# A graph network's two attentions: destination rows of the outer two lanes by one-hot products instead of gathers

## The chip, the core and the metric

The kernel runs on one core of a Trainium2 chip. The metric is the device time of one execution in microseconds. Five engines take part: TensorE (matrix products and transposes, into PSUM), VectorE, ScalarE, GpSimd (here it issues the gathers) and SyncE (it issues loads). Each engine runs its own list of instructions in order, and engines wait for each other by semaphores.

## The reference

100,000 nodes of 128 features and 50,000 edges, sorted by destination, pass through four layers. The change touches the two attention layers, the second and the third.

```python
def _L1_gnn_ref(x, edge_attr, edge_index, Wq, Wk, We, Wv, Wo, bo, ...):
    ...
    score = K[src_idx] * Q[dst_idx] * (1.0 / np.sqrt(D_HEAD)) * E
    score = jnp.exp(jnp.clip(jnp.sum(score, axis=-1, keepdims=True), -5.0, 5.0))
    msg = V[src_idx] * score
    wV = jax.ops.segment_sum(msg, dst_idx, num_segments=N)
    Z = jax.ops.segment_sum(score, dst_idx, num_segments=N)
    h_attn = (wV / (Z + 1e-06)).reshape(N, D_MODEL)
    ...

def _L2_gnn_ref(x, edge_index, ...):
    ...
    dot = jnp.sum(K[src] * Q[dst], axis=-1, keepdims=True) / np.sqrt(D).astype(np.float32)
    score = jnp.exp(jnp.clip(dot, -5.0, 5.0))
    msg = V[src] * score
    wV = jax.ops.segment_sum(msg, dst, num_segments=n)
    Z = jax.ops.segment_sum(score, dst, num_segments=n)
    h_out = (wV / (Z + 1e-06)).reshape(n, H * D)
```

K, Q and V are 128x128 products of the node rows, in eight heads of 16. For each edge the kernel needs the node row of its source (for K and V) and of its destination (for Q).

## The kernel before, in words

Nodes are cut into 131 spans of 768 (`SPAN`, six tiles of 128). A plan at the start (`plan_slots`) finds for each span a window of 512 edges that holds all edges with their destination in it, and lays the window out as four lanes of 128 edges. As edges are sorted by destination, a lane's destinations lie in a known part of the span (`WINDOWS`): lane 0 in its tiles 0 and 1, lanes 1 and 2 in wider parts, lane 3 in tiles 4 and 5. The plan fails over to another program (`general`) when that doesn't hold.

Both attentions (`attention1_spans`, L2888, and `attention2_spans`, L3280) take the spans in order. One span goes through these steps:

1. SyncE loads 8 columns of row numbers (`idx_load`), GpSimd issues eight gathers of 128 rows (`edges_fetch`, `gather`, L611): four lanes of source rows, four of destination rows. Six slots (`SLOTS`) let it run ahead; it waits for the destination rows of the span six back to be turned.
2. TensorE turns the four source tiles into one PSUM bank (`edges_turn_src`, L2741), ScalarE copies them to SBUF (`edges_copy_src`, L2794), TensorE turns the four destination tiles into the same bank (`edges_turn_dst`, L2749), ScalarE copies those (`edges_copy_dst`, L2799).
3. TensorE projects to K, V and Q (`edges_project`, L2762 to L2769), ScalarE copies Q (`edges_copy_query`, L2807).
4. VectorE multiplies, sums per head and clips (`edges_dot`, L2831 to L2851), ScalarE takes the exponential (`edges_score`, L2816), VectorE weighs the values (`edges_weigh`, L2860).
5. VectorE makes one-hot tiles of the lanes' destinations (`edges_mark`, L2373, four compares of 256 and 384 columns), TensorE sums messages by node with them (`edges_sum`, L2784), VectorE divides (`nodes_weigh`, `nodes_invert`, `nodes_mean`).
6. Attention 1 then multiplies by another matrix, adds the own rows and stores. Attention 2 adds the own rows, normalises (ScalarE, L3398 and L3403, three tiles each), turns the result (L3377) and stores three tables.

What sets each engine's order is `walk`: it is given a list of (lag, step) pairs, and at time t runs, in the order of the list, each step for span t - lag. Steps of one list stand in line behind each other, and a step that waits holds all behind it. The loop is unrolled six times.

The PSUM bank for turned rows, the bank pair for K and V and the one for Q are single: the projection of a span waits until the messages of the span before are weighed.

## Time and profile before

| | |
|---|---|
| median of 3 runs | 7820.76 us (7805.39 to 7821.87) |
| the profiled execution | 7815.83 us, its span from first to last instruction 7813.6 us |
| busy share of the span | PE 73%, DVE 64%, POOL 53%, ACT 51% |
| DMA | 1592.33 MB, mean 204 GB/s |
| mean granted TensorE clock | 0.890 of 2.4 GHz |

In the rows, PE is TensorE's products, PEld its weight loads, DVE is VectorE, ACT ScalarE, POOL GpSimd, SP SyncE; a q behind the name is the engine's sequencer, which issues DMAs. Times are from the start of the span. Attention 1 runs from about 1950 to 3300 us, attention 2 from about 4565 to 5950. The granted clock is what TensorE was given: 1.0 is 2.4 GHz, 0.5 is 1.2 GHz. In a row of the chain, the number in brackets is how long the engine sat idle before the instruction and what ended that.

### The profile page before, as it was taken

The page shows a single profiled execution, that of the slowest core. Times are in us where ns is not written, and L with a number is a line of the kernel's source. Part 1 is how long each engine was busy: PE and PEld are TensorE (multiplying, and loading weights), DVE is VectorE, ACT ScalarE, POOL GpSimd, SP SyncE. Part 2 cuts the span into 40 slices and gives each one's busy share as a digit, 9 for nine tenths or more (in the row PEclk, how much of TensorE's full clock was granted, in tenths as well). Part 3 has the DMA queues.
Part 4 walks back from the last instruction along what each step waited for, and adds up shares of the span by engine and source line. Part 5 has one row for each costly group of instructions (what it writes and reads, how often), then busy time and mean ns, then how long its engine had stood idle before and what let it go on. Part 6 is the DMA issues. An engine that isn't in the chain of part 4 may idle for free. (4 is left out here: it accounts for less than half of the span.)

```text
span 7813.6 us, 129548 instructions
## 1 busy us (share of the span) xinstructions
PE 5671.0 (73%) x31653; PEld 4304.4 (55%) x31653; DVE 5021.6 (64%) x16749; ACT 3967.0 (51%) x8951; POOL 4129.7 (53%) x3964
## 2 busy tenths in 40 slices
PE   0038887887788888799963358888886666666688
PEld 0027666665677777655542246666664444444576
DVE  5865558999566666666666657777774444444566
ACT  4974545666333333334459955555554333333466
POOL 1027776776777777500000047777774888888100
PEclk7569999999999999999975579999998888888899
DMA  5876668999444444366679956666664444443899
GB/s 154 245 219 208 207 205 283 338 336 297 121 130 129 133 129 130 114 221 226 226 280 389 389 205 205 205 205 205 201 201 135 73 71 71 71 71 64 291 396 375
DMA packets 1064803, 1592.33 MB, mean 204 GB/s; under 512 B 217603, under 2 KB 669511, under 8 KB 1064562
## 3 DMA queue, kind: packets, MB, share of 16 engines
q1 hardware_dynamic: 762194, 971.51, 37.9%
q0 software_dynamic: 170464, 259.07, 15.0%
q10 hardware_dynamic: 132048, 360.64, 12.1%
q8 instruction: 39, 0.64, 0.0%
q14 instruction: 58, 0.48, 0.0%
HBM read 892.10 MB, written 696.62 MB: 203 GB/s over the span
## 5 line engine op out<-in xcount | busy, mean ns | idle before, releaser
L611 POOL DMA_INDIRECT f_l_rows<-f_h,f_l_end x2096 | 2015.1, 961 | 1967.3 <-DMA f_l_end<-kept_idx 1328.9
L611 POOL DMA_INDIRECT f_gcn_rows<-f_table,f_gcn_end x1048 | 1056.1, 1008 | 787.8 <-DMA f_gcn_end<-kept_idx 476.7
L2634 PE MATMUL f_gcn_total<-f_gcn_hot,f_gcn_rows 128*128 128x256 f32 (+1 forms) x2096 | 638.3, 448 | 233.0 <-DVE f_gcn_hot L2373 120.4
L604 POOL DMA_INDIRECT f_sum<-f_l_edges_sums,f_l_edges_target x392 | 626.9, 1599 | 147.6 <-issue 117.7
L2784 PE MATMUL f_l_sums<-f_l_message,f_l_hot 128*128 128x136 f32 x5240 | 660.7, 282 | 7.1 <-DVE f_l_hot L2373 5.8
L2784 PEld LDWEIGHTS f_l_sums<-f_l_message,f_l_hot 128*128 128x128 f32 x5240 | 636.0, 193 | 8.4 <-issue 8.1
L2634 PEld LDWEIGHTS f_gcn_total<-f_gcn_hot,f_gcn_rows 128*128 128x128 f32 x2096 | 380.9, 191 | 443.0 <-issue 129.4
L2583 DVE SCALAR_TENSOR_TENSOR f_gcn_y<-f_gcn_product,kept_dis,const_rows 128x128 f32<-128x128 f32 x1572 | 429.0, 341 | 292.5 <-PE f_gcn_product L2646 288.7
L2764 PE MATMUL f_l_kv<-const_matrices,f_l_rows_T 128*128 128x256 f32 x2096 | 567.6, 405 | 2.1 <-ACT f_l_rows_T L2799 2.1
L2807 ACT ACTIVATE f_l_query<-f_l_q 128x512 f32<-128x512 f32 x262 | 156.4, 597 | 753.6 <-PE f_l_q L2769 753.6
L2660 ACT ACTIVATE f_gcn_acc_T<-f_gcn_total 128x768 f32<-128x768 f32 x262 | 212.3, 810 | 619.3 <-PE f_gcn_total L2634 619.3
L3503 DVE TENSOR_TENSOR f_l_edges_soft<-f_l_edges_positive,f_l_edges_sp_tail 128x512 f32<-128x512 f32 x98 | 67.9, 693 | 703.3 <-ACT f_l_edges_sp_tail L1781 703.3
L611 POOL DMA_INDIRECT f_l_edges_rows<-f_h,f_l_edges_end x392 | 408.1, 1041 | 190.4 <-issue 115.5
L3176 ACT ACTIVATE f_ffn_hidden<-f_ffn_up,const_columns 128x384 f32<-128x384 f32 x524 | 275.4, 576 | 411.8 <-PE f_ffn_up L3150 411.8
L2831 DVE TENSOR_TENSOR f_l_terms<-f_l_kv,f_l_query 128x512 f32<-128x512 f32 x262 | 181.1, 691 | 450.6 <-ACT f_l_query L2807 397.0
L3251 PE MATMUL f_add_turned<-const_identity,f_add_scaled 128*128 128x128 f32 x786 | 201.8, 430 | 338.8 <-ACT f_add_scaled L3232 338.8
L2764 PEld LDWEIGHTS f_l_kv<-const_matrices,f_l_rows_T 128*128 128x128 f32 x2096 | 378.8, 196 | 103.1 <-issue 62.9
L2646 PEld LDWEIGHTS f_gcn_product<-const_matrices,f_gcn_acc_T 128*128 128x128 f32 x3144 | 392.9, 192 | 13.7
L2646 PE MATMUL f_gcn_product<-const_matrices,f_gcn_acc_T 128*128 128x128 f32 x3144 | 393.6, 275 | 0.0
L3150 PE MATMUL f_ffn_up<-f_ffn_normed,const_matrices 128*128 128x384 f32 x1048 | 386.6, 492 | 3.6 <-DVE f_ffn_normed L3121 3.6
L3159 PE MATMUL f_ffn_down<-f_ffn_hidden,const_matrices 128*128 128x384 f32 x1048 | 380.8, 486 | 0.0
L3251 PEld LDWEIGHTS f_add_turned<-const_identity,f_add_scaled 128*128 128x128 f32 x786 | 149.6, 221 | 391.3 <-ACT f_add_scaled L3232 271.1
(251 smaller groups left out, 13841.8 us busy)
## 6 DMA issues: line engine op xcount, KB each, us to landing
f_gcn_own<-f_table SPq DMA_DIRECT2D x262, 384.0 KB, 5.3
f_table<-f_norm_out SPq DMA_DIRECT2D x131, 384.0 KB, 2.7
f_table<-f_gcn_result ACTq DMA_DIRECT2D x131, 384.0 KB
f_x<-f_gcn_result ACTq DMA_DIRECT2D x131, 384.0 KB
f_h<-f_gcn_normed ACTq DMA_DIRECT2D x131, 384.0 KB
f_l_own<-f_h SPq DMA_DIRECT2D x131, 384.0 KB
f_y<-f_l_y ACTq DMA_DIRECT2D x131, 384.0 KB
f_ffn_ys<-f_y SPq DMA_DIRECT2D x262, 192.0 KB
```

The lines of the kernel that those rows point to most:

```text
L604: pool.indirect_dma_start(accumulator, bass.IndirectOffsetOnAxis(ap=st["target"][:, s, lane:lane + 1], axis=0), st["sums"][:, s % 2, lane, ...
L611: pool.indirect_dma_start(rows[:, lane, :], None, table, bass.IndirectOffsetOnAxis(ap=numbers[:, lane:lane + 1], axis=0)).then_inc(done, 16)
L2583: last = nc.vector.scalar_tensor_tensor(out=y[:, s % 2, r, :], in0=product[s % 2][:, r // 3, r % 3 * D:(r % 3 + 1) * D], scalar=k["dis6"][ ...
L2634: last = nc.tensor.matmul(total[s % 2][:, b, low - b * THIRD:high - b * THIRD], rows[:, s, lane, :], hot[:, s % 2, HOT_AT[lane]:HOT_AT[lan ...
L2646: last = nc.tensor.matmul(product[s % 2][:, r // 3, r % 3 * D:(r % 3 + 1) * D], acc_T[:, s % 2, r // 3, r % 3 * D:(r % 3 + 1) * D], weight ...
L2660: nc.scalar.activation(acc_T[:, s % 2, :, :], halves(total[s % 2]), ACT.Copy).then_inc(copied, 1)
L2764: nc.tensor.matmul(st["kv"][:, b, lane % 2 * 2 * D:(lane % 2 + 1) * 2 * D], st["rows_T"][:, lane, :], w_kv, start=bias is None, stop=True, ...
L2784: last = nc.tensor.matmul(st["sums"][:, t // 3, t % 3 * SUMS:(t % 3 + 1) * SUMS], st["hot"][:, s % 2, at:at + P], st["message"][:, s % 2, ...
L3150: last = nc.tensor.matmul(up[s % 2][:, f, 0:THIRD], k["W"][f"ffn_up{f}"], normed[:, s, :], start=True, stop=True)
L3159: last = nc.tensor.matmul(down[s % 2][:, 0:THIRD], k["W"][f"ffn_down{f}"], hidden[:, s % 2, f, :], start=f == 0, stop=f == 1)
L3176: last = nc.scalar.activation(hidden[:, s % 2, f, :], up[s % 2][:, f, 0:THIRD], ACT.Relu, bias=k["col"][b])
L3251: last = nc.tensor.transpose(turned[s % 2][:, r // 3, r % 3 * D:(r % 3 + 1) * D], scaled[:, s % 2, r, :], k["identity"][:, :])
```

## The change

Destination rows of lanes 0 and 3 are no longer gathered. SyncE loads, for each span, the lane's 128 destination numbers, repeated on all partitions (`wanted`, 64 KB a lane), and the two own tiles in which the lane's destinations lie (`near_own`, 128 KB a lane). VectorE compares the numbers with each tile's node numbers (`picks_mark`: four compares of 128x128 a span) and gets one-hot tiles. TensorE multiplies the own tiles by them (`picks_turn_dst`: two products a lane, added up in PSUM), which gives the turned destination rows directly; lanes 1 and 2 are gathered and turned as before. So six gathers stand for eight, two transposes for four and four products are new.

Three things make this possible: the plan stores the windows to DRAM (`slot_rows`) so that a lane's numbers can be loaded as a row, one GpSimd instruction makes a table of node numbers (`node_id`), and VectorE's list is moved by one span, so that its one-hot tiles for span t are made while it works on the dots of span t - 1. ScalarE's lists are put in another order: the exponential of span t - 1 now stands behind the copy of the source rows of span t, and in attention 2 the destination copy stands ahead of the stores.

```diff
+PICKED = ((0, (0, 1)), (LANES - 1, (TILES - 2, TILES - 1)))
+FETCHED = (1, 2)
...
@@ plan_slots, SyncE
                 sp.wait_ge(edges_out, 14 * 16)
+                sp.wait_ge(windows_in, groups * 16)
+                sp.dma_start(slot_rows.rearrange("c q w -> q c w"), window[:, :, :]).then_inc(rows_out, 16)
+                sp.wait_ge(rows_out, 16)
@@ plan_slots, GpSimd
+                nc.gpsimd.iota(k["node_id"][:, :], pattern=[[P, n_chunks * TILES]], base=0, channel_multiplier=1,
+                               allow_small_or_imprecise_dtypes=True)
...
+def picks_load(ed, pk, sp, slot_rows, table, n, s):
+
+    if reused(n, SLOTS):
+
+        sp.wait_ge(ed["dst_turned"], n - SLOTS + 1)
+    slot = slot_rows.rearrange("c (g q) w -> (c g) q w", g=GROUP)
+    for i, (lane, tiles) in enumerate(PICKED):
+        at = 2 * LANES + lane
+        sp.dma_start(pk["wanted"][:, s, i, :], slot[bass.ds(n, 1), at:at + 1, :].rearrange("c q w -> (c q) w").to_broadcast([P, P])
+                     ).then_inc(pk["wanted_in"][s], 16)
+        sp.dma_start(flat(pk["own"][:, s, 2 * i:2 * i + 2, :]), span_of(table, n)[:, tiles[0] * D:(tiles[0] + 2) * D]
+                     ).then_inc(pk["own_in"][s], 16)
+
+
+def picks_fetch(ed, pool, table, n, s, turn):
...
+    gather(pool, ed["rows"][:, s, :, :], table, ed["end"][:, s, :], LANES, ed["gathered"][s])
+    first = LANES + FETCHED[0]
+    gather(pool, ed["rows"][:, s, first:, :], table, ed["end"][:, s, first:], len(FETCHED), ed["gathered"][s])
+
+
+def picks_mark(ed, pk, nc, dve, k, n, s, turn):
+
+    dve.wait_ge(pk["wanted_in"][s], (turn + 1) * 32)
+    if reused(n, 2):
+
+        dve.wait_ge(ed["dst_turned"], n - 1)
+    for i, (_, tiles) in enumerate(PICKED):
+        for j, tile in enumerate(tiles):
+            last = nc.vector.tensor_scalar(pk["hot"][:, s % 2, 2 * i + j, :], pk["wanted"][:, s, i, :],
+                                           k["node_id"][:, bass.ds(n * TILES + tile, 1)], None, ALU.is_equal)
+    last.then_inc(pk["hot_ready"], 1)
...
+def picks_turn_dst(ed, pk, nc, pe, k, n, s, turn):
+
+    pe.wait_ge(ed["src_copied"], n + 1)
+    for r in FETCHED:
+        nc.tensor.transpose(ed["turned"][:, r * D:(r + 1) * D], ed["rows"][:, s, LANES + r, :], k["identity"][:, :])
+    pe.wait_ge(pk["own_in"][s], (turn + 1) * 32)
+    pe.wait_ge(pk["hot_ready"], n + 1)
+    for i, (lane, _) in enumerate(PICKED):
+        for j in range(2):
+            last = nc.tensor.matmul(ed["turned"][:, lane * D:(lane + 1) * D], pk["own"][:, s, 2 * i + j, :],
+                                    pk["hot"][:, s % 2, 2 * i + j, :], start=j == 0, stop=j == 1)
+    last.then_inc(ed["dst_turned"], 1)
...
@@ attention1_spans
-                walk(sp, n_chunks, [(0, load), (4, load_own)])
+                walk(sp, n_chunks, [(0, load), (0, lambda n, s, turn: picks_load(ed, pk, sp, slot_rows, table, n, s)), (4, load_own)])
...
-                walk(dve, n_chunks, [(2, lambda n, s, turn: nodes_weigh(ed, nc, dve, n, s)),
-                                     (2, lambda n, s, turn: nodes_invert(ed, nc, dve, n, s)),
-                                     (2, mean),
-                                     (5, stats),
-                                     (1, lambda n, s, turn: edges_mark(ed, nc, dve, k, n, s)),
-                                     (0, lambda n, s, turn: edges_dot(ed, nc, dve, k, True, n, s)),
-                                     (0, lambda n, s, turn: edges_weigh(ed, nc, dve, n, s))])
+                walk(dve, n_chunks, [(3, lambda n, s, turn: nodes_weigh(ed, nc, dve, n, s)),
+                                     (3, lambda n, s, turn: nodes_invert(ed, nc, dve, n, s)),
+                                     (3, mean),
+                                     (6, stats),
+                                     (0, lambda n, s, turn: picks_mark(ed, pk, nc, dve, k, n, s, turn)),
+                                     (2, lambda n, s, turn: edges_mark(ed, nc, dve, k, n, s)),
+                                     (1, lambda n, s, turn: edges_dot(ed, nc, dve, k, True, n, s)),
+                                     (1, lambda n, s, turn: edges_weigh(ed, nc, dve, n, s))])
...
                 walk(act, n_chunks, [(0, lambda n, s, turn: edges_copy_src(ed, nc, act, n)),
+                                     (1, lambda n, s, turn: edges_score(ed, nc, act, n, s)),
                                      (0, lambda n, s, turn: edges_copy_dst(ed, nc, act, n)),
...
-                                     (4, store),
-                                     (0, lambda n, s, turn: edges_score(ed, nc, act, n, s))])
+                                     (4, store)])
...
@@ attention2_spans: loads, gathers, TensorE's and VectorE's lists as above
                 walk(act, n_chunks, [(0, lambda n, s, turn: edges_copy_src(ed, nc, act, n)),
+                                     (5, norm),
+                                     (1, lambda n, s, turn: edges_score(ed, nc, act, n, s)),
+                                     (4, lambda n, s, turn: ln_deviate(ln, nc, act, n, s)),
                                      (5, norm_rest),
+                                     (0, lambda n, s, turn: edges_copy_dst(ed, nc, act, n)),
                                      (5, store_normed),
-                                     (0, lambda n, s, turn: edges_copy_dst(ed, nc, act, n)),
                                      (4, store_new),
                                      (6, copy_turned),
                                      (0, lambda n, s, turn: edges_copy_query(ed, nc, act, n)),
-                                     (7, store_turned),
-                                     (4, norm),
-                                     (0, lambda n, s, turn: edges_score(ed, nc, act, n, s)),
-                                     (3, lambda n, s, turn: ln_deviate(ln, nc, act, n, s))])
+                                     (7, store_turned)])
```

Line numbers move with the change (L2794 becomes L2802, and so on). The first place is ScalarE in attention 2, from the query copy of a span to the destination copy of the next; f_l_rows_T are the copied rows (sources first, then destinations), f_l_message<-f_l_clipped is the exponential. Before:

```order
L2807 ACTIVATE f_l_query<-f_l_q 128x512
L3424 DMA f_h_T<-f_l_normed_T 128x768
L3398 ACTIVATE f_l_normed<-f_l_new,f_l_ln_shift,f_l_ln_scale 128x128 x3
L2816 ACTIVATE f_l_message<-f_l_clipped 128x4x8
L187 ACTIVATE f_l_ln_logvar<-f_l_ln_var,f_l_ln_eps 128x6
L190 ACTIVATE f_l_ln_scale<-f_l_ln_logvar 128x6
L2790 REGISTER_ALU
L2794 ACTIVATE f_l_rows_T<-f_l_edge_turned 128x512
L3403 ACTIVATE f_l_normed<-f_l_new,f_l_ln_shift,f_l_ln_scale 128x128 x3
L3420 DMA f_h<-f_l_normed 128x768
L2799 ACTIVATE f_l_rows_T<-f_l_edge_turned 128x512
```

The same stretch of ScalarE's list with the change:

```order
L2815 ACTIVATE f_l_query<-f_l_q 128x512
L3513 DMA f_h_T<-f_l_normed_T 128x768
L2798 REGISTER_ALU
L2802 ACTIVATE f_l_rows_T<-f_l_edge_turned 128x512
L3487 ACTIVATE f_l_normed<-f_l_new,f_l_ln_shift,f_l_ln_scale 128x128 x3
L2824 ACTIVATE f_l_message<-f_l_clipped 128x4x8
L187 ACTIVATE f_l_ln_logvar<-f_l_ln_var,f_l_ln_eps 128x6
L190 ACTIVATE f_l_ln_scale<-f_l_ln_logvar 128x6
L3492 ACTIVATE f_l_normed<-f_l_new,f_l_ln_shift,f_l_ln_scale 128x128 x3
L2807 ACTIVATE f_l_rows_T<-f_l_edge_turned 128x512
L3509 DMA f_h<-f_l_normed 128x768
```

The source copy moved from behind the exponential and the two logarithm steps to the place behind the query copy, and the store f_h moved behind the destination copy.

The second place is TensorE in attention 2, one span from the source transposes to the first projection. Before, and then with the change:

```order
L2741 MATMUL f_l_edge_turned<-const_identity,f_l_rows 128x128 x4
L2784 MATMUL f_l_sums<-f_l_message,f_l_hot 128x136 x10
L2749 MATMUL f_l_edge_turned<-const_identity,f_l_rows 128x128 x4
L3377 MATMUL f_l_turned<-const_identity,f_l_normed 128x128 x6
L2762 MATMUL f_l_kv<-kept_bias_rows,const_ones 128x512
```

```order
L2957 MATMUL f_l_edge_turned<-const_identity,f_l_rows 128x128 x4
L2792 MATMUL f_l_sums<-f_l_message,f_l_hot 128x136 x10
L2965 MATMUL f_l_edge_turned<-const_identity,f_l_rows 128x128 x2
L2970 MATMUL f_l_edge_turned<-f_l_pick,f_l_near_own 128x128 x4
L3466 MATMUL f_l_turned<-const_identity,f_l_normed 128x128 x6
L2770 MATMUL f_l_kv<-kept_bias_rows,const_ones 128x512
```

Two of the four destination transposes became four products, at the same place in the list.

## Rows read from the trace of the kernel before

**Rows 1.** Busy time by stretch of both attentions: us and instructions, clock, DMA, GB/s

```profile
core 0: us, PE busy (x) PEld busy (x) DVE busy (x) ACT busy (x) POOL busy (x), PEclk, DMA share, GB/s
2100.00:3200.00 1100.00, 942.00 (x6546) 811.11 (x6545) 710.13 (x1747) 429.56 (x874) 833.78 (x874) 1.00 0.44 130
4700.00:5800.00 1100.00, 912.13 (x5621) 700.71 (x5621) 809.44 (x2656) 588.09 (x1379) 836.40 (x866) 0.97 0.62 204
```

**Rows 2.** The source copy's line in attention 1, then 2: ns, first and last start

```profile
L2794 ACT ACTIVATE f_l_rows_T<-f_l_edge_turned x131: 578/597/598, 1965.3 to 3277.2; 128x512 f32<-128x512 f32 x131
...
L2794 ACT ACTIVATE f_l_rows_T<-f_l_edge_turned x131: 577/597/597, 4579.5 to 5927.6; 128x512 f32<-128x512 f32 x131
```

**Rows 3.** Groups of instructions, the gathers, 2100 to 3200 and 4700 to 5800

```profile
L611 POOL DMA_INDIRECT f_l_rows<-f_h,f_l_end x874 | 835.2, 956 | 266.5 <-issue 240.3 <-PE f_l_edge_turned L2749 26.2
...
L611 POOL DMA_INDIRECT f_l_rows<-f_h,f_l_end x866 | 837.0, 967 | 263.9 <-issue 262.4 <-PE f_l_edge_turned L2749 1.5
```

**Rows 4.** Instructions in order of time, TensorE in one span of attention 1

```profile
2602.98 0.60 PE L2749 MATMUL f_l_edge_turned<-const_identity,f_l_rows 128*128 128x128 f32 x4
...
2603.42 0.49 PE L2974 MATMUL f_l_turned<-const_identity,f_l_att 128*128 128x128 f32 x3
...
2606.78 1.05 PE L2769 MATMUL f_l_q<-const_matrices,f_l_rows_T 128*128 128x128 f32 x8
...
2607.67 0.49 PE L2992 MATMUL f_l_total<-const_identity,f_l_own 128*128 128x128 f32 x3
...
2610.22 0.66 PE L2741 MATMUL f_l_edge_turned<-const_identity,f_l_rows 128*128 128x128 f32 x4 [1.41 <-DMA f_l_rows<-f_h,f_l_end]
```

**Rows 5.** The same view, one span of attention 2

```profile
5207.88 0.60 ACT L2807 ACTIVATE f_l_query<-f_l_q 128x512 f32<-128x512 f32 x1 [3.52 <-PE f_l_q L2769]
...
5208.11 2.48 PE L2784 MATMUL f_l_sums<-f_l_message,f_l_hot 128*128 128x136 f32 x20
...
5210.17 0.23 ACT L2816 ACTIVATE f_l_message<-f_l_clipped 128x32 f32<-128x32 f32 x1 [0.36 <-DVE f_l_clipped L2851]
...
5210.76 0.60 ACT L2794 ACTIVATE f_l_rows_T<-f_l_edge_turned 128x512 f32<-128x512 f32 x1
...
5211.25 1.25 ACT L3403 ACTIVATE f_l_normed<-f_l_new,f_l_ln_shift,f_l_ln_scale 128x128 f32<-128x128 f32 x3
...
5211.41 0.66 PE L2749 MATMUL f_l_edge_turned<-const_identity,f_l_rows 128*128 128x128 f32 x4 [0.82 <-ACT f_l_rows_T L2794]
...
5212.92 0.60 ACT L2799 ACTIVATE f_l_rows_T<-f_l_edge_turned 128x512 f32<-128x512 f32 x1 [0.41 <-ACT f_l_normed L3403]
...
5213.57 0.38 PE L2762 MATMUL f_l_kv<-kept_bias_rows,const_ones 3*128 3x512 bf16 x1 [0.85 <-ACT f_l_rows_T L2799]
...
5217.84 0.60 ACT L2807 ACTIVATE f_l_query<-f_l_q 128x512 f32<-128x512 f32 x1 [3.52 <-PE f_l_q L2769]
...
5218.47 0.69 DVE L2831 TENSOR_TENSOR f_l_terms<-f_l_kv,f_l_query 128x512 f32<-128x512 f32 x1 [1.76 <-ACT f_l_query L2807]
```

**Rows 6.** VectorE's compares: four in the plan; a group in attention 2

```profile
81.63 0.82 DVE L2308 TENSOR_SCALAR plan_under<-kept_loc 128x131 f32<-128x131 f32 x4
...
L2373 DVE TENSOR_SCALAR f_l_hot<-kept_near,kept_loc 128x384 f32<-128x384 f32 x212 | 83.9, 438 | 0.0
```

**Rows 7.** A stretch at the low clock in attention 2, and its query copy

```profile
5253.00:5263.00 10.00, 9.01 (x28) 5.92 (x27) 4.19 (x14) 2.35 (x4) 7.61 (x8) 0.54 0.55 175
...
5261.85 0.60 ACT L2807 ACTIVATE f_l_query<-f_l_q 128x512 f32<-128x512 f32 x1 [6.89 <-PE f_l_q L2769]
```

**Rows 8.** The page's DMA queues: packets, MB, share of 16 engines

```profile
q1 hardware_dynamic: 762194, 971.51, 37.9%
...
q10 hardware_dynamic: 132048, 360.64, 12.1%
```

**Rows 9.** The plan in order of time

```profile
14.95 0.83 POOL L2209 IOTA kept_near<- 128x768 f32 x1
...
74.62 3.89 PE L2338 MATMUL plan_turned<-const_identity,plan_window 128*128 128x128 f32 x17 [55.43 <-DMA plan_window<-flat_edges,plan_slot_i]
...
86.87 0.15 DVE L2327 TENSOR_SCALAR kept_in_reach<-plan_verdict 1x1 int32<-1x1 f32 x1 [0.33 <-PE plan_verdict L2342]
```

More of the change, by code:

```diff
@@ L2887, in nodes_mean, with picks_state @@
     last.then_inc(st["mean_done"], 1)
-def attention1_spans(nc, k, table, y_T, n_chunks, valid):
+def picks_state(sbuf, sem):
+    pk = {}
+    pk["own"] = sbuf("near_own", [P, SLOTS, 4, D])
+    pk["wanted"] = sbuf("wanted", [P, SLOTS, 2, P])
+    pk["hot"] = sbuf("pick", [P, 2, 4, P])
+    pk["own_in"] = [sem(f"near_in{s}") for s in range(SLOTS)]
+    pk["wanted_in"] = [sem(f"wanted_in{s}") for s in range(SLOTS)]
+    pk["hot_ready"] = sem("pick_ready")
+    return pk
+def picks_load(ed, pk, sp, slot_rows, table, n, s):
[8 more added lines that the diff above has]
+                     ).then_inc(pk["own_in"][s], 16)
@@ new lines, in picks_fetch @@
+def picks_fetch(ed, pool, table, n, s, turn):
+    if reused(n, SLOTS):
+        pool.wait_ge(ed["dst_turned"], n - SLOTS + 1)
+    pool.wait_ge(ed["ends_in"][s], (turn + 1) * 16)
+    pool.sem_inc(ed["pool_passed"])
+    gather(pool, ed["rows"][:, s, :, :], table, ed["end"][:, s, :], LANES, ed["gathered"][s])
[10 more added lines that the diff above has]
+    last.then_inc(pk["hot_ready"], 1)
@@ new lines, in picks_turn_src @@
+def picks_turn_src(ed, nc, pe, k, n, s, turn):
+    pe.wait_ge(ed["gathered"][s], (turn + 1) * (LANES + len(FETCHED)) * 16)
+    if reused(n, 1):
+        pe.wait_ge(ed["dst_copied"], n)
+    for r in range(LANES):
+        last = nc.tensor.transpose(ed["turned"][:, r * D:(r + 1) * D], ed["rows"][:, s, r, :], k["identity"][:, :])
+    last.then_inc(ed["src_turned"], 1)
+def picks_turn_dst(ed, pk, nc, pe, k, n, s, turn):
[9 more added lines that the diff above has]
+    last.then_inc(ed["dst_turned"], 1)
@@ L2917, in load @@
                     if reused(n, SLOTS):
-                        sp.wait_ge(ed["gathered"][s], turn * 2 * LANES * 16)
+                        sp.wait_ge(ed["gathered"][s], turn * (LANES + len(FETCHED)) * 16)
                     idx_load(nc, k, sp, ed["end"], n, s, ed["ends_in"][s])
@@ L2933, in _ @@
             def _(pool):
-                walk(pool, n_chunks, [(0, lambda n, s, turn: edges_fetch(ed, pool, table, n, s, turn))])
+                walk(pool, n_chunks, [(0, lambda n, s, turn: picks_fetch(ed, pool, table, n, s, turn))])
             @block.vector
@@ L3309, in load @@
                     if reused(n, SLOTS):
-                        sp.wait_ge(ed["gathered"][s], turn * 2 * LANES * 16)
+                        sp.wait_ge(ed["gathered"][s], turn * (LANES + len(FETCHED)) * 16)
                     idx_load(nc, k, sp, ed["end"], n, s, ed["ends_in"][s])
@@ L3318, in load_x @@
                     sp.dma_start(flat(xs[:, s, :, :]), span_of(x, n)).then_inc(loaded[s], 16)
-                walk(sp, n_chunks, [(0, load), (2, load_x)])
+                walk(sp, n_chunks, [(0, load), (0, lambda n, s, turn: picks_load(ed, pk, sp, slot_rows, table, n, s)), (2, load_x)])
                 for s in range(SLOTS):
@@ L3327, in _ @@
             def _(pool):
-                walk(pool, n_chunks, [(0, lambda n, s, turn: edges_fetch(ed, pool, table, n, s, turn))])
+                walk(pool, n_chunks, [(0, lambda n, s, turn: picks_fetch(ed, pool, table, n, s, turn))])
             @block.vector
@@ L3738, in _, with spans @@
                 walk(act, n_chunks, [(0, size), (0, decay), (0, tail)])
-def spans(nc, k, x, flat_edges, ends_rho, src_keys, edge_T, out, n_nodes, n_blocks, n_chunks):
+def spans(nc, k, x, slot_rows, ends_rho, src_keys, edge_T, out, n_nodes, n_blocks, n_chunks):
     valid = n_nodes - (n_chunks - 1) * SPAN
```

51 lines of the change are left out of this document (29 added, 22 removed).

## The prediction

> **What bounds the kernel now.** I read the stretches of both attentions first (busy time of each engine, clock, DMA share), then the spacing of one instruction that runs once a span, then GpSimd's idle time, then the chain of one span in order of time. Both attentions take about 10 us a span on GpSimd: 874 gathers in 1100 us in the first, 866 in the second [rows 1, 3]. A gather is busy 0.96 us, and nearly every one is followed by 0.30 us of issue (240.3 us over 874), so eight cost 8 x 1.255 = 10.04 us. GpSimd never rests in either attention. That alone doesn't say that it bounds both.
>
> In **attention 1** it does. The copy of the source rows runs 131 times from 1965.3 to 3277.2, a period of (3277.2 - 1965.3) / 130 = 10.09 us [rows 2], which is the gathers' 10.04. TensorE ends its span and then sits 1.41 us until the last gather lands [rows 4]. Everything else on TensorE follows without a gap, so its own span is 10.09 - 1.41 = 8.68 us.
>
> In **attention 2** it does not. The period is (5927.6 - 4579.5) / 130 = 10.37 us [rows 2], yet the gathers' only idle time there is issue [rows 3], and no row of TensorE's span waits for a gather [rows 5]. The 9.96 us between two query copies (5207.88 and 5217.84) are a loop through four engines: query copy, VectorE's terms to the clip, the exponential at 5210.17, two small logarithm steps, the source copy at 5210.76, the destination transposes, the second half of the normalisation (5211.25), the store's issue behind it, the destination copy at 5212.92, the projection at 5213.57, and the next query copy. The source rows are turned ahead of the sums, which start at 5208.11, but their copy stands behind the exponential in ScalarE's queue. The mean is 0.41 us above this loop: 0.3 of it I give to spans at the low TensorE clock (below), the rest to the turn of the unrolled loop.
>
> **The change, part by part.**
> Gathers: six in place of eight, 6 x 1.255 = 7.53 us a span [rows 3]. GpSimd stops being a bound in both attentions. The first span of each starts two gathers sooner, 2.5 us each, 5 us together.
>
> TensorE: two transposes go, four one-hot products come. Four transposes start at 2602.98 and the next work at 2603.42, 0.11 us each; four fp32 products of 128 columns start at 2606.78 and the next work at 2607.67, 0.22 us each [rows 4]. The step grows by 4 x 0.22 - 2 x 0.11 = 0.67 us, and in attention 1 it lies on TensorE's path. Attention 1: 8.68 + 0.67 = **9.35 us** a span, 0.74 less than 10.09; times 131 spans is **97 us**. The products wait for the one-hot tiles and the loaded rows, and the turns and the projection queue behind them; both are made or asked for at least a span ahead, so I cost the waits at nothing. If that cover goes, VectorE's span is what TensorE sees.
>
> VectorE: four compares of 128 columns a span. Four compares over 131 columns took 0.82 us [rows 6], the nearest row; I take 0.82. Lower bound 0.5 (no fixed part: two fifths of a span's four hot tiles, which cover 1280 columns in 1.3 us), upper bound 4 x 0.44 = 1.75 (the 384-column compare beside the gathers [rows 6]). In attention 1 VectorE is busy 710 / 109 = 6.5 us a span [rows 1], with the compares 7.3: room in 9.35. In attention 2 it waits 1.76 us for the query copy at 5218.47 [rows 5]; its tightest span is 9.96 - 1.76 + 0.82 = 9.02 us. The moves of its other steps by one span are a renaming: dot and weigh of span t-1 still follow the projection of t-1.
>
> ScalarE, attention 2: the loop rewritten from [rows 5], with the query copy at 0. It ends at 0.60; the source copy follows, 0.63 to 1.23, as the rows are turned by then; the first half of the normalisation, three instructions like the second half's 1.25, to 2.5; the exponential, whose input is there at 2.29 as now, stands behind it and starts at 2.5; it and the two small steps took 5210.17 to 5210.76, some 0.65 with the last one's end, so to 3.2; the second half, 1.25, to 4.45; the destination copy at 4.48, before the store's issue now, where it stood at 5212.92 - 5207.88 = 5.04. TensorE has the products by then (0.23 + 2.48 for the sums, + 1.11, + 0.17 to drain = 4.0). The loop is 5.04 - 4.48 = **0.56 us** shorter: 9.40 us, above VectorE's 9.02 and GpSimd's 7.53. Behind the source copy stand the normalisation and the exponential: should a gather come late, they now wait for it too. It comes some five spans early.
>
> Low clock, attention 2: the granted clock averages 0.97 there and 1.00 in attention 1 [rows 1]; at 5253 it is 0.54, and the projection that ends at 5261.85 took 6.89 us of ScalarE's waiting in place of 3.52 [rows 7], 3.4 us lost. A clock of 0.97 is 6% of the 1100 us at half, so 33 us lost over 107 spans, 0.3 each. TensorE waits twice a span there for ScalarE's copies, 0.82 and 0.85 us [rows 5], and only for the destination copy after, some 0.5; attention 1 kept 1.00 with 1.41 us idle in each span. I credit 0.2 of the 0.3. So attention 2 goes from 10.37 to about **9.6 us**, 0.77 x 131 = **101 us**.
>
> SyncE: four more loads a span, two of 64 KB and two of 128 KB, behind the index load; the next index load queues behind them. They wait for the destination turn six spans back, as the gather does, so nobody waits for them sooner. DMA: 512 more packets a span. The two hardware queues' means are 0.379 x 16 x 7813.6 / 762194 = 62 ns and 0.121 x 16 x 7813.6 / 132048 = 115 ns a packet [rows 8]; over 16 engines 2.0 to 3.7 us, on 0.62 x 10.37 = 6.4 us now in attention 2 [rows 1]. I take the lower, since the new packets are 512 and 1024 bytes and that queue's mean is the nearer: 8.4, under 9.6. By the upper end 10.1, which would bind. The two gathers that go are not subtracted.
> The Trainium skill, "DMA: Bandwidth & Descriptors", section Bandwidth, speaks against the change here: it says that transfers under 64 KB are descriptor-dominated and that only some 1 MB reaches good rates. From its 0.95 us for 64 KB and 6.15 us for 1 MB I estimate 1.3 us for 128 KB and 4.5 us for the four, so 10.9 us of DMA a span in attention 2.
>
> Plan: one more counting instruction on GpSimd, 0.83 us at most [rows 9], while VectorE waits for the ends; and a 1.1 MB store of the windows, issued when they have landed (74.62) and hidden by VectorE's work to 86.87 [rows 9]. Nothing.
>
> Sum: 97 + 101 + 5 = 203 us. The profiled execution took 7815.83 us (span 7813.6), 5 under the median of 7820.76. 7816 - 203 = **7613 us**. A measurement of this kernel can tell 0.2%, 16 us.
>
> **The rivals.**
> (a) *Attention 2 keeps its period*, because its loop never hung on the gathers and the reordering only trades one wait for another (the exponential now behind the normalisation, weigh behind that). For: three engines come within 0.4 us of each other. Against: 0.56 us by the rows. 7816 - 102 = 7714.
> (b) *The compares are dear*: 1.75 us. VectorE's span in attention 2 is 9.96 - 1.76 + 1.75 = 9.95 and nothing is won there but the clock; attention 1 stays 9.35. 7816 - 102 - 26 = 7688.
> (c) *DMA binds attention 2*: at 115 ns a packet 10.1 us, 0.27 x 131 = 35 us won, 7679; at 140 ns a packet, dearer than either queue's mean, 10.9 us, 0.5 x 131 = 69 us lost there and 7783 in all. For: SyncE issues six transfers a span where it issued two. Against: the new packets are the smallest of that queue's data. The Trainium skill's estimate above ("DMA: Bandwidth & Descriptors", Bandwidth) is the case of 140 ns.
> (d) *Slower: the low clock spreads in attention 2.* Price 3.4 us a span [rows 7]; it decides from 203 / 3.4 = 60 slow spans of the 262, against some ten in 107 now. For: the waits move to other places, and a long one beside the loop's turn is where it fell. Against: attention 1. With half of attention 2's 131 spans low, 66 x 3.4 = 224 us lost: 7837.
> (e) *More than forecast*: the normalisation hides in the exponential's shadow and attention 2 runs at VectorE's 9.02 plus 0.15 of loop turns, 1.2 x 131 = 157 us: 7816 - 102 - 157 = 7557.
>
> **How the numbers follow.** The forecast, 7565 to 7665, 58%; (a) 12%, (b) 7%, (c) 9%, of it 3% at 140 ns, (d) 4%, (e) 10%. The range from 7550 to 7715 leaves out (d), the 3% of (c), and the far ends of the others. Faster by over 0.2%: 0.91, all cases but (d) and 5% for two of the rivals together eating the gain to within 16 us; within it 0.05; slower 0.04.
>
> **What would show it.** Right: attention 1's period 9.35 with no wait for gathers in TensorE's row and GpSimd idle over 1.5 us a span; products at 0.22 us; four compares in 0.8 us; attention 2's source copy 0.6 us behind the query copy, its period 9.5 to 9.7, clock 0.99 or more. Wrong: a wait of TensorE for the one-hot tiles or the loads, a period over 10 us in attention 2, or a DMA share near 1.

## The result and the profile after

The changed kernel takes 7530.93 us (median, 7527.38 to 7536.01), the kernel before 7821.32 in the same comparison: ratio 0.9636, 95% interval 0.9619 to 0.9652. That is 290 us less, where 203 were forecast; 7530.93 lies 19 us below the lower end of the range. The profiled execution spans 7525.1 us against 7813.6.

First the source copy's line again, in attention 1 and then in attention 2 (x131, shortest, median and longest in ns, first and last start), beside [rows 2]:

```profile
L2802 ACT ACTIVATE f_l_rows_T<-f_l_edge_turned x131: 592/597/597, 1964.6 to 3141.7; 128x512 f32<-128x512 f32 x131
...
L2802 ACT ACTIVATE f_l_rows_T<-f_l_edge_turned x131: 591/597/599, 4441.7 to 5637.6; 128x512 f32<-128x512 f32 x131
```

Attention 1 went from 1311.9 us between first and last copy to 1177.1, a period of 9.05 us a span; attention 2 from 1348.1 to 1195.9, 9.20 a span. The two differences, 134.8 and 152.2, make 287.0 of the 288.5 us between the two spans. The first copies start 0.7 us sooner in attention 1 and, counted from its last copy, 2.3 us sooner in attention 2; 1.5 us are lost behind. The stages between and behind bring nothing of note.

The busy time of both attentions, beside [rows 1] (columns as there):

```profile
core 0: us, PE busy (x) PEld busy (x) DVE busy (x) ACT busy (x) POOL busy (x), PEclk, DMA share, GB/s
2100.00:3050.00 950.00, 950.00 (x6895) 855.79 (x6893) 769.69 (x2092) 401.25 (x836) 612.49 (x638) 1.00 0.61 174
4560.00:5560.00 1000.00, 973.23 (x6419) 771.55 (x6418) 907.45 (x3151) 589.63 (x1417) 679.96 (x662) 1.00 0.77 258
```

TensorE is busy for all of the first stretch and for 97% of the second, at the full clock (2.4 GHz) in both. GpSimd is no bound any more: 612 of 950 us, 680 of 1000. The gathers' groups, beside [rows 3] (busy us, mean ns of one, idle time ahead of them and what ended it):

```profile
L611 POOL DMA_INDIRECT f_l_rows<-f_h,f_l_end x638 | 613.7, 962 | 337.8 <-DMA f_l_end<-kept_idx 171.3 <-issue 165.9 <-PE f_l_edge_turned L2970 0.6
...
L611 POOL DMA_INDIRECT f_l_rows<-f_h,f_l_end x662 | 680.3, 1028 | 320.3 <-issue 196.3 <-PE f_l_edge_turned L2970 110.2 <-DMA f_l_end<-kept_idx 13.8
```

A gather is followed by issue only, as before, but GpSimd now also waits for its index load (171.3 us in attention 1) or, in attention 2, for a slot that TensorE frees. Six spans ahead, neither reaches TensorE.

One span of attention 1 on TensorE in order of time, beside [rows 4]:

```profile
2603.75 0.60 PE L2957 MATMUL f_l_edge_turned<-const_identity,f_l_rows 128*128 128x128 f32 x4
2604.19 2.48 PE L2792 MATMUL f_l_sums<-f_l_message,f_l_hot 128*128 128x136 f32 x20
2606.51 0.38 PE L2965 MATMUL f_l_edge_turned<-const_identity,f_l_rows 128*128 128x128 f32 x2
2606.73 1.06 PE L2970 MATMUL f_l_edge_turned<-f_l_pick,f_l_near_own 128*128 128x128 f32 x8
2607.62 0.49 PE L3061 MATMUL f_l_turned<-const_identity,f_l_att 128*128 128x128 f32 x3
...
2612.20 0.81 PE L3081 MATMUL f_l_total<-f_l_att_T,const_matrices 128*128 128x384 f32 x2
2612.84 0.60 PE L2957 MATMUL f_l_edge_turned<-const_identity,f_l_rows 128*128 128x128 f32 x4
```

No row waits. The four products take 0.89 us from their start to the next work (0.22 each), the two transposes 0.22 (0.11 each), as forecast. The span is 9.09 us, start to start. Note the last product's row: it is written down as 0.81 us, yet the next span starts 0.64 us behind its start.

One span of attention 2, ScalarE from query copy to destination copy, beside [rows 5]:

```profile
5214.00 0.60 ACT L2815 ACTIVATE f_l_query<-f_l_q 128x512 f32<-128x512 f32 x1 [2.93 <-PE f_l_q L2777]
...
5214.73 0.60 ACT L2802 ACTIVATE f_l_rows_T<-f_l_edge_turned 128x512 f32<-128x512 f32 x1
5215.22 1.25 ACT L3487 ACTIVATE f_l_normed<-f_l_new,f_l_ln_shift,f_l_ln_scale 128x128 f32<-128x128 f32 x3
5216.38 0.22 ACT L2824 ACTIVATE f_l_message<-f_l_clipped 128x32 f32<-128x32 f32 x1
...
5216.94 1.25 ACT L3492 ACTIVATE f_l_normed<-f_l_new,f_l_ln_shift,f_l_ln_scale 128x128 f32<-128x128 f32 x3
5218.09 0.57 ACT L2807 ACTIVATE f_l_rows_T<-f_l_edge_turned 128x512 f32<-128x512 f32 x1
```

The destination copy stands 4.09 us behind the query copy (5218.09 - 5214.00), where it stood at 5.04 before and was forecast at 4.48. Other spans have it later, where it waits for TensorE's rows: in the mean of 109 spans (4560 to 5560) it is 4.29, and 5.19 in 106 spans of the kernel before (4700 to 5800). What limits this stage now is seen on TensorE, in one span and in the groups of the stretch (columns as in [rows 3]):

```profile
5205.35 2.58 PE L2792 MATMUL f_l_sums<-f_l_message,f_l_hot 128*128 128x136 f32 x20 [0.65 <-DVE f_l_hot L2381]
...
L2792 PE MATMUL f_l_sums<-f_l_message,f_l_hot 128*128 128x136 f32 x2180 | 278.9, 283 | 22.3 <-DVE f_l_hot L2381 11.7 <-issue 9.7
...
L2770 PE MATMUL f_l_kv<-kept_bias_rows,const_ones 3*128 3x512 bf16 x217 | 83.4, 384 | 4.5
```

In 109 spans TensorE waits 22.3 us for the hot tiles that the sums need (or for its own issue), and 4.5 for the destination copy. The kernel before waited 187.8 us for ScalarE's two copies in 106 spans (4700 to 5800; 0.82 and 0.85 in the span of [rows 5]). VectorE makes these hot tiles right behind the four new compares.

### The profile page after: what moved, and what is told of

It is laid out like the page before. It is cut to its first block and busy times, and to the rows that moved or that the text cites. A ratio compares the mean times of both kernels' runs of the same rounds, so it can differ in the third digit from the quotient of the medians.

```text
span 7525.1 us, 137319 instructions
## 1 busy us (share of the span) xinstructions
PE 5762.6 (77%) x33225; PEld 4457.7 (59%) x33225; DVE 5231.9 (70%) x17797; ACT 3938.3 (52%) x8951; POOL 3673.5 (49%) x3441
## 5 line engine op out<-in xcount | busy, mean ns | idle before, releaser
L611 POOL DMA_INDIRECT f_l_rows<-f_h,f_l_end x1572 | 1559.2, 992 | 2116.4 <-DMA f_l_end<-kept_idx 1560.6
L2772 PE MATMUL f_l_kv<-const_matrices,f_l_rows_T 128*128 128x256 f32 x2096 | 547.8, 394 | 2.5 <-ACT f_l_rows_T L2807 1.4
L2772 PEld LDWEIGHTS f_l_kv<-const_matrices,f_l_rows_T 128*128 128x128 f32 x2096 | 368.4, 191 | 97.4 <-issue 59.8
L2381 DVE TENSOR_SCALAR f_gcn_hot<-kept_near,kept_loc 128x256 f32<-128x256 f32 (+1 forms) x1048 | 338.4, 385 | 37.5 <-PE f_gcn_total L2642 29.4
```

What stands on the lines that cost most here:

```text
L611: pool.indirect_dma_start(rows[:, lane, :], None, table, bass.IndirectOffsetOnAxis(ap=numbers[:, lane:lane + 1], axis=0)).then_inc(done, 16)
L2381: last = nc.vector.tensor_scalar(hot[:, u, at:at + high - low], k["near"][:, low:high], k["loc"][:, bass.ds(n * LANES + lane, 1)], None, A ...
L2772: nc.tensor.matmul(st["kv"][:, b, lane % 2 * 2 * D:(lane % 2 + 1) * 2 * D], st["rows_T"][:, lane, :], w_kv, start=bias is None, stop=True, ...
```

## The experiments

All times are medians of the run beside the kernel before on the same chip; periods are worked out as above, from the first and last of the 131 source copies.

| kernel | us | ratio to before, 95% interval | attention 1 | attention 2 |
|---|---|---|---|---|
| before | 7811 to 7821 | | 10.09 | 10.37 |
| the change | 7530.93 | 0.9636 (0.9619 to 0.9652) | 9.05 | 9.20 |
| order alone | 7815.49 | 1.0001 (0.9991 to 1.0011) | 10.11 | 10.34 |
| products alone | 7671.77 | 0.9810 (0.9787 to 0.9833) | 9.21 | 10.16 |
| one lane by products | 7484.53 | 0.9572 (0.9550 to 0.9594) | 8.84 | 9.03 |
| hot tiles first | 7502.80 | 0.9594 (0.9571 to 0.9616) | 9.06 | 9.00 |
| hot first, normalisation behind | 7495.52 | 0.9589 (0.9570 to 0.9608) | 9.06 | 8.91 |
| mixture | 7462.93 | 0.9549 (0.9529 to 0.9570) | 8.87 | 8.90 |
| products, compares doubled | 7905.10 | 1.0112 (1.0092 to 1.0132) | 9.94 | 11.20 |
| own-row loads doubled | 7531.82 | 0.9635 (0.9616 to 0.9655) | 9.06 | 9.21 |
| compares doubled, loop shifted | 7607.02 | 0.9724 (0.9700 to 0.9748) | 9.07 | 9.79 |

### The order without the products

```diff
...
-walk(pool, n_chunks, [(0, lambda n, s, turn: picks_fetch(ed, pool, table, n, s, turn))])
+walk(pool, n_chunks, [(0, lambda n, s, turn: edges_fetch(ed, pool, table, n, s, turn))])
...
-(0, lambda n, s, turn: picks_turn_dst(ed, pk, nc, pe, k, n, s, turn)),
+(0, lambda n, s, turn: edges_turn_dst(ed, nc, pe, k, n, s)),
...
-(0, lambda n, s, turn: picks_mark(ed, pk, nc, dve, k, n, s, turn)),
...
```

> Both attentions with all eight gathers and four plus four transposes as before, no one-hot products, no loads and compares for them; kept from the change are only ScalarE's new orders, the renamed lags and the stored windows. Theory (in attention 2 the new order and the six gathers are each worth little alone: the loop through ScalarE falls to 9.0 us, but eight gathers of 1.255 us stand at 10.04): attention 1 stays at 10.05 to 10.1 us a span, attention 2 at 10.04 to 10.15 with GpSimd now its bound and TensorE waiting for gathers, 0.25 x 131 = 33 us won, 7788 us (7770 to 7805). Rival A (the order alone makes attention 2's gain, as the prediction's loop of four engines had it, the gathers being no bound there): attention 2 at 9.2 or less, 7660 to 7670. Rival B (the order does nothing): 10.37, 7820. The low clock: if TensorE's waits for ScalarE's copies bring it, it is gone in attention 2; if it is the pace, it stays.

Measured: 7815.49 us, ratio 1.0001; 10.11 and 10.34 a span. No gain at all, so the time is rival B's, yet the trace shows the theory's mechanism. TensorE's two groups with a wait in attention 2 (4700 to 5500), and the gathers:

```profile
L2770 PE MATMUL f_l_kv<-kept_bias_rows,const_ones 3*128 3x512 bf16 x156 | 60.0, 384 | 43.2 <-ACT f_l_rows_T L2807 42.8
L2749 PE MATMUL f_l_edge_turned<-const_identity,f_l_rows 128*128 128x128 f32 x308 | 52.8, 296 | 97.4 <-DMA f_l_rows<-f_h,f_l_end 97.4
...
L611 POOL DMA_INDIRECT f_l_rows<-f_h,f_l_end x619 | 612.3, 989 | 188.6 <-issue 186.8 <-PE f_l_edge_turned L2757 1.8
```

TensorE waits 97.4 us for gathers, where no row waited for one before. A gather costs (612.3 + 188.6) / 619 = 1.29 us here, and eight make 10.35, the period that is measured. The 33 us of the expectation went with the price of 1.255, which is attention 1's; in attention 2 the kernel before already had (837.0 + 262.4) / 866 = 1.27 [rows 3], 10.16 for eight, 2% under its period. Gathers and loop were two bounds that lay side by side.

### The products without the order

```diff
 walk(act, n_chunks, [(0, lambda n, s, turn: edges_copy_src(ed, nc, act, n)),
-                     (5, norm),
-                     (1, lambda n, s, turn: edges_score(ed, nc, act, n, s)),
-                     (4, lambda n, s, turn: ln_deviate(ln, nc, act, n, s)),
                      (5, norm_rest),
+                     (5, store_normed),
                      (0, lambda n, s, turn: edges_copy_dst(ed, nc, act, n)),
-                     (5, store_normed),
...
-                     (7, store_turned)])
+                     (7, store_turned),
+                     (4, norm),
+                     (0, lambda n, s, turn: edges_score(ed, nc, act, n, s)),
+                     (3, lambda n, s, turn: ln_deviate(ln, nc, act, n, s))])
```

(and the exponential last in attention 1's walk)

> The changed kernel with ScalarE's orders of before in both attentions (the exponential last, the source copy behind it, the stores ahead of the destination copy); the products, their loads and compares and six gathers stay. Theory (attention 1 is paced by TensorE alone, attention 2 by its loop through ScalarE): attention 1 at 9.09 to 9.15, 125 to 130 us won; attention 2 keeps its loop of 9.96, as the products end 0.2 us before the destination copy could start anyway, 10.0 to 10.4 a span, 0 to 45 us won; 7650 to 7695 us in all. Rival (attention 2 was slow through the gathers or what they do to the DMA, not through the order): attention 2 at 9.2 to 9.5, 7540 to 7580. Rival (the order pays in attention 1 too): attention 1 at 9.4 or more.

Measured: 7671.77 us; 9.21 and 10.16 a span. Attention 2 stays with its old loop, now seen as TensorE's waits for ScalarE's two copies (4700 to 5500):

```profile
L2770 PE MATMUL f_l_kv<-kept_bias_rows,const_ones 3*128 3x512 bf16 x158 | 60.7, 384 | 16.8 <-ACT f_l_rows_T L2807 16.8
...
L2965 PE MATMUL f_l_edge_turned<-const_identity,f_l_rows 128*128 128x128 f32 x158 | 34.6, 300 | 74.4 <-ACT f_l_rows_T L2802 74.4
```

74.4 us over 79 spans are 0.94 us of waiting for the source copy. So in attention 2 the order is worth nothing with eight gathers (0.03 us a span), the products 0.21 without the order, and both together 1.17: the gain is theirs jointly. In attention 1 the products alone bring 0.88 of 1.04 us in the mean. The median span is 9.11 us there, against 9.09 with the order too: of the 20 us between the two runs 9 lie in the first three spans, the rest mostly at the turns of the loop.

### One lane by products, three by gathers

```diff
-PICKED = ((0, (0, 1)), (LANES - 1, (TILES - 2, TILES - 1)))
-FETCHED = (1, 2)
+PICKED = ((0, (0, 1)),)
+FETCHED = (1, 2, 3)
...
```

> One outer lane by products (lane 0), three by gathers: seven gathers, three plus four transposes, two products, two compares, two loads. Theory (attention 1 is TensorE's own span with 0.22 a product and 0.11 a transpose: 9.09 - 2 x 0.22 + 0.11 = 8.76, and GpSimd's 7 x 1.255 = 8.79 beside it): attention 1 at 8.8 to 8.9, 25 to 38 us less than the changed kernel; attention 2: TensorE 8.63, ScalarE's loop 9.01, seven gathers of 1.27 to 1.325 there 8.9 to 9.27: 9.05 to 9.25, 0 to 20 us less; 7475 to 7510 in all. Rival (VectorE's compares set attention 2's pace): 9.20 - 0.4 = 8.8 there, 7445. Rival (GpSimd becomes the bound in both, gathers dearer than in the trace): 9.1 and 9.4, 7560.

Measured: 7484.53 us, less than the change; 8.84 and 9.03. In attention 1 GpSimd has nothing but issue between its gathers again, while TensorE is busy for 948.77 of the 950 us, so the two bounds meet (2100 to 3050):

```profile
L611 POOL DMA_INDIRECT f_l_rows<-f_h,f_l_end x750 | 721.8, 962 | 228.6 <-issue 228.6
```

(721.8 + 228.6) / 750 x 7 = 8.87. In attention 2 seven gathers at 1.295 (612.7 + 188.7 over 619) give 9.06, near the measured 9.03, but they don't pace most spans: the median span is 8.91, and between 4700 and 5500 TensorE waits 4.2 us for gathers, 28.9 for the destination copy and 5.9 for hot tiles. Both lanes by products over-corrected in attention 1: the second lane adds 0.33 us to a TensorE that is then the bound, and relieves a GpSimd that no longer is.

### Hot tiles ahead of the compares

In both attentions:

```diff
-(0, lambda n, s, turn: picks_mark(ed, pk, nc, dve, k, n, s, turn)),
 (2, lambda n, s, turn: edges_mark(ed, nc, dve, k, n, s)),
+(0, lambda n, s, turn: picks_mark(ed, pk, nc, dve, k, n, s, turn)),
```

> The changed kernel with VectorE making the span's hot tiles ahead of the four compares, in both attentions; nothing else moves. Theory (attention 2 loses 0.2 us a span where TensorE's sums wait for hot tiles that stand behind the compares on VectorE; the floor behind it is TensorE's own 8.96 and ScalarE's loop of 9.01): attention 2 at 9.0 to 9.05, attention 1 unchanged at 9.09, 20 to 25 us less than the changed kernel, 7505 us. Rival (the uneven spans of 8.89 to 9.52 come from the turn of the unrolled loops, not from the compares): attention 2 stays at 9.2, 7531.

Measured: 7502.80 us; attention 2 at 9.00, attention 1 unchanged. The sums' wait is gone, the destination copy's is what is left (4700 to 5500):

```profile
L2792 PE MATMUL f_l_sums<-f_l_message,f_l_hot 128*128 128x136 f32 x1784 | 223.0, 280 | 0.0
...
L2770 PE MATMUL f_l_kv<-kept_bias_rows,const_ones 3*128 3x512 bf16 x178 | 68.4, 384 | 16.7 <-ACT f_l_rows_T L2807 16.7
```

So the place of the compares, not their being there, cost 0.2 us a span.

### The normalisation behind the destination copy

On top of the last edit, in attention 2:

```diff
-(5, norm),
 (1, lambda n, s, turn: edges_score(ed, nc, act, n, s)),
 (4, lambda n, s, turn: ln_deviate(ln, nc, act, n, s)),
-(5, norm_rest),
 (0, lambda n, s, turn: edges_copy_dst(ed, nc, act, n)),
+(5, norm),
+(5, norm_rest),
```

> The changed kernel with the hot tiles ahead of the compares in both attentions, and in attention 2 both halves of the normalisation behind the destination copy on ScalarE. Theory (with hot tiles first attention 2 is at TensorE's own span of 8.87 but for a wait of 0.2 us a span for the destination copy, which stands behind the normalisation): that wait goes, attention 2 at 8.88 to 8.95 in place of 9.00, 7490 us (7485 to 7500). Rival (the normalisation now ends too late for the transposed copy and the query copy behind it): attention 2 at 9.1 or more, 7515 or more.

Measured: 7495.52 us; attention 2 at 8.91. TensorE is busy for 694.76 of 700 us there (4700 to 5400): it is the bound, and a better order of ScalarE has 0.07 us a span left to win.

### The mixture

Attention 1 with one lane by products, attention 2 with both and the two edits above.

```diff
-pk = picks_state(sbuf, sem)
+pk = picks_state(sbuf, sem, PICKED_1, FETCHED_1)
...
-pk = picks_state(sbuf, sem)
+pk = picks_state(sbuf, sem, PICKED_2, FETCHED_2)
```

(`PICKED_1` is lane 0 alone, `PICKED_2` both outer lanes.)

> A mixture put together from the runs so far: attention 1 with one outer lane by products (seven gathers), attention 2 with both lanes by products (six gathers), hot tiles ahead of the compares there, and both halves of the normalisation behind the destination copy on ScalarE. Theory (each attention then stands at its own floor: attention 1 at seven gathers, 7 x 1.267 = 8.87, attention 2 at TensorE's own 8.87 with products): attention 1 at 8.84 a span as in the run with one lane, attention 2 at 8.88 to 8.95; 7503 - 0.22 x 131 - 0.08 x 131 = 7464 us (7455 to 7475). Rival (the normalisation behind the destination copy delays the query copy): attention 2 at 9.1 or more, 7487 or more.

Measured: 7462.93 us, 8.87 and 8.90 a span: the fastest of all, 68 us below the change by the two medians, the two taken in different comparisons.

### Products and compares doubled

```diff
-for i, (lane, _) in enumerate(PICKED):
+for i, (lane, _) in list(enumerate(PICKED)) * times:
...
-for i, (_, tiles) in enumerate(PICKED):
+for to, (i, (_, tiles)) in [(x, y) for x in ("hot_again", "hot")[2 - times:] for y in enumerate(PICKED)]:
```

(`times` is 2 for the products of attention 1 and the compares of attention 2, else 1.)

> The changed kernel with each product computed twice in attention 1 and each compare twice in attention 2 (the second time into the tile that counts). Theory (attention 1 is at TensorE's own span, so 0.89 us more of products are all paid; in attention 2 the loop from the sums over VectorE to the next sums' hot tiles is 8.7 us, so of 0.78 us more of compares 0.4 to 0.75 are paid): attention 1 at 9.98, attention 2 at 9.6 to 9.95, 7531 + 117 + 50 to 98 = 7700 to 7745 us. Rival in attention 1 (something else than TensorE paces it): 9.3 to 9.6. Rival in attention 2 (the compares lie beside other work, as the prediction costed them): 9.2 to 9.25, and then 7650 in all.

Measured: 7905.10 us. Attention 1 goes to 9.94: of 0.89 us more of products 0.89 are paid, so TensorE's own span is the pace. Attention 2 goes to 11.20, which neither expectation had. From the 18th span on five spans in six take 9.2 to 10.0 us and one 18.4 to 20.0 (19.3 in the mean). VectorE in one such span, in order of time, and TensorE:

```profile
4990.72 0.69 DVE L2868 TENSOR_TENSOR f_l_message<-f_l_kv,f_l_message 128x512 f32<-128x512 f32 x1 [0.29 <-ACT f_l_message L2824]
4994.36 0.17 DVE L200 SCALAR_TENSOR_TENSOR f_l_ln_shift<-f_l_ln_mean,f_l_ln_scale 128x6 f32<-128x6 f32 x1 [2.96 <-issue]
4994.48 0.21 DVE L2877 TENSOR_SCALAR f_l_weight<-f_l_sums 128x48 f32<-128x48 f32 x1
4999.04 0.17 DVE L154 TENSOR_TENSOR f_l_ln_gap<-f_l_ln_stats 128x6 f32<-128x6 f32 x1 [4.34 <-issue]
...
5006.41 4.90 PE L2792 MATMUL f_l_sums<-f_l_message,f_l_hot 128*128 128x136 f32 x20 [8.40 <-DVE f_l_hot L2381]
```

VectorE stands still twice, for 7.3 us together, and waits for nobody that the profile shows. The first time is ahead of L200, the first step of its loop's body. The loop runs 20 times (11 spans stand ahead of it, written out), so it goes back to its start 19 times, and 19 spans are long; going into it the first time costs nothing of the kind. TensorE waits 8.40 us behind VectorE, and then runs the sums at half the clock (4.90 us for 2.58; granted 0.50 from 5006 to 5011). The page's instruction queue points to what VectorE was doing:

```profile
q14 instruction: 162, 1.32, 0.1%
```

162 packets, against 62 in the change. Of the 100 more, 96 lie in attention 2 (104 from 4558 to 6015, against 8 in the change from 4440 to 5640), about five for each going back.

### The same compares, the loop shifted

```diff
 ln_set_eps(ln, nc)
+for i in range(64):
+    nc.vector.memset(pad[:, i:i + 1], 0.0)
```

(in attention 2, ahead of VectorE's loop; compares doubled in both attentions, products single)

> The changed kernel with each compare made twice in both attentions (products single), and 64 one-column memsets on VectorE ahead of attention 2's loop, which shift the loop's place in VectorE's instruction stream and do nothing else. In the run with doubled compares attention 2 took five spans of 9.6 to 10.0 us and then one of 19.2, in which VectorE stood still for 2.96 and 4.34 us with no releaser but issue, and the instruction queue moved 162 packets in place of 62. Theory (those stalls are instructions fetched again at the turn of the loop, and hang on where the body of some 290 instructions lies): shifted, the turn costs no fetch, about 62 instruction packets, attention 2 at 9.6 to 9.9 a span, attention 1 at 9.09 as VectorE has room there; 7531 + 0.4 to 0.7 x 131 = 7585 to 7625 us. Rival 1 (the body's length alone does it): 11.2 again, 7790 us. Rival 2 (the stalls are semaphore waits that the profile does not show, brought by the longer VectorE span): 11.2 again with 62 packets or 162. Rival 3 (the compares cost nothing beside other work, all of the loss was the stall): 9.2, 7531.

Measured: 7607.02 us, 9.07 and 9.79 a span. The page's queue, and attention 2's busy time (4800 to 5400):

```profile
q14 instruction: 64, 0.52, 0.0%
...
4800.00:5400.00 600.00, 549.55 (x3611) 433.91 (x3611) 556.78 (x2020) 338.02 (x798) 392.57 (x368) 1.00 0.73 241
```

With 64 instructions that do nothing ahead of the same loop, attention 2 is 1.4 us a span faster, its longest span behind the 12th is 10.2 us, and 9 instruction packets move in it. The compares that are doubled in attention 1 too, which they were not in the run before, move the loop's place as well, so the shift is not 64 alone. Both runs together point to instructions that are fetched where the loop goes back, and to the loop's place as what decides whether they must be. Without the stall four more compares cost 9.79 - 9.20 = 0.59 us of their 0.77 in attention 2, and nothing in attention 1.

### Own-row loads doubled

```diff
-sp.dma_start(flat(pk["own"][:, s, 2 * i:2 * i + 2, :]), span_of(table, n)[:, tiles[0] * D:(tiles[0] + 2) * D]
-             ).then_inc(pk["own_in"][s], 16)
+for to in ("own", "own_again"):
+    sp.dma_start(flat(pk[to][:, s, 2 * i:2 * i + 2, :]), span_of(table, n)[:, tiles[0] * D:(tiles[0] + 2) * D]
+                 ).then_inc(pk["own_in"][s], 16)
...
-pe.wait_ge(pk["own_in"][s], (turn + 1) * 32)
+pe.wait_ge(pk["own_in"][s], (turn + 1) * 64)
```

> The changed kernel with the two 128 KB loads of own rows made twice a span, the second time into a tile that nobody reads, though TensorE waits for both: 256 more packets a span in both attentions. Theory (DMA is off the path: its share of 0.61 and 0.77 rises by 256 x 62 / 16 = 1.0 us a span at most, to 0.72 and 0.88): periods unchanged, 9.05 and 9.20 to 9.25, 7531 us (7525 to 7540). Rival (c of the prediction: at 140 ns a packet 2.2 us more, 9.3 us of DMA a span in attention 2, and slower gathers with it): attention 2 at 9.4 to 9.6, 7560 to 7585.

Measured: 7531.82 us, 9.06 and 9.21: no difference. The DMA share in attention 2 rises to 0.87 (4700 to 5400, the change has 0.77 there):

```profile
4700.00:5400.00 700.00, 679.78 (x4477) 538.24 (x4476) 635.72 (x2203) 410.72 (x986) 467.20 (x455) 1.00 0.87 285
```

0.10 x 9.2 = 0.92 us for 256 packets of 1 KB, some 58 ns each over 16 engines, and off the path even so.

## Why the prediction was right or wrong

**Right.** The direction; that attention 1 was bound by gathers and attention 2 was not quite; that attention 1 would then stand at TensorE's own span; the 0.67 us of products for transposes, 0.22 and 0.11 each. The waits that were costed at nothing cost nothing in attention 1. DMA did not bind.

**Wrong: "everything else on TensorE follows without a gap, so its own span is 10.09 - 1.41 = 8.68 us".** It is 8.42. The span that was read, in the kernel before, and the product ahead of its wait:

```profile
2600.17 0.66 PE L2741 MATMUL f_l_edge_turned<-const_identity,f_l_rows 128*128 128x128 f32 x4 [1.52 <-DMA f_l_rows<-f_h,f_l_end]
2600.66 2.48 PE L2784 MATMUL f_l_sums<-f_l_message,f_l_hot 128*128 128x136 f32 x20
...
2608.00 0.81 PE L2994 MATMUL f_l_total<-f_l_att_T,const_matrices 128*128 128x384 f32 x2
```

The 1.41 us of [rows 4] begin at the modelled end of the last product. In a chain without a wait the next work starts 0.64 us behind that product's start, not 0.81, so the wait hid 0.17 more; the transposes behind the wait took 0.49 to the next work where they take 0.44 in the chain; and the span was 10.05 long (2610.22 - 2600.17). 10.05 - 1.58 - 0.05 + 0.67 = 9.09, the span that is measured. The miss is 0.26 us x 131 = 34 us, and some 4 more came in the first four spans, which took 6.5 to 8.7 us each.

**Wrong: "the destination copy at 4.48".** It is at 4.09. Again ends were added where starts follow each other closer: a copy of 0.60 us lets the next instruction start 0.49 us behind it, three of the normalisation take 1.16 us and not 1.25, and the three small steps from the exponential 0.56 and not 0.65. In this span the loop fell by 0.95 us and not by 0.56, to 9.0 (by 0.90 in the mean), and other bounds took over: TensorE's own 8.9 and VectorE's path from the sums to the next hot tiles. Rival (e) had the size (9.17 a span), in part by luck, and half of the place: VectorE, but through the hot tiles behind the compares, which the prediction didn't look at ("so I cost the waits at nothing" spoke of the one-hot tiles of the products and the loaded rows alone). That wait is 0.2 us a span, as the swap showed.

**Wrong in size: the low clock, 0.2 of 0.3 us.** All of it went: the granted clock is 1.00 from 4560 to 5560. Outside the 11 longest of the 130 distances, the copies of before stood 10.11 us apart in the mean, so it had cost about 0.26 us a span. The reason given, TensorE's fewer waits for ScalarE's copies, is not shown. A span waited 1.77 us for them before, at 0.97 [rows 1]; 1.15 with products alone, at 1.00; and 0.55 with the order alone, at 0.98, where 1.26 of waits for gathers came beside them (both 4700 to 5500). By all waits together, 1.8 and 1.8 against 1.15, the runs agree with fewer waits, but no run varied these alone. Why short stretches at 1.2 GHz came at all in the kernel before stays open.

**The gathers' price.** Right, but not by the number that is cited: 240.3 / 874 is 0.27 us of issue and not 0.30. With the 26.2 us that the row puts down to TensorE it is 266.5 / 874 = 0.305, so a gather costs 1.26 and eight 10.08, the period. With one lane by products, where nothing but issue stands between the gathers, it is 0.305 too (228.6 / 750).

**DMA.** Forecast 8.4 us a span in attention 2, 10.1 at the upper end; measured 0.77 x 9.20 = 7.1, 0.7 above the 6.4 of before with two gathers gone. The Trainium skill's estimate in the prediction ("DMA: Bandwidth & Descriptors", Bandwidth) made it 10.9, which the trace does not bear out: two more 128 KB loads took 0.92 us of the engines' time where that estimate has 2.6.

**The compares.** From start to start four take 0.82 us in attention 1, as forecast, and 0.77 in attention 2; they are off the path in attention 1, but on it in attention 2. Of the 5 us for earlier first spans 3.0 came (0.7 and 2.3). In all the gain was 38 us above the forecast in attention 1 (134.8 for 97) and 51 in attention 2 (152.2 for 101), and of both the steps that follow each other closer than written ends are the greater part.

## What to carry to other kernels

Take a step's cost from the start of one instruction to the start of the next in a stretch without waits, and not from written ends: the ends overlap, which came to 0.26 us a span in one stage here and 0.39 in the other. When two bounds lie within 2%, relieving either alone shows little, as both halves of this change did apart in attention 2 (0.03 and 0.21 us a span of 1.17); judge such edits together. Then split the relief until both engines meet: one lane by products was better than two in attention 1, where GpSimd and TensorE then meet, and a helper step belongs behind the one that somebody waits for.
